# Expert feed-forward on one core: the absolute-value sum of a tile's result moves to another place in ScalarE's program

**Profile.** How to read it: one execution, slowest core, us unless ns; L and a number is a source line. 1 busy time by engine, 2 the same in 40 slices (tenths; PEclk the granted TensorE clock), 3 DMA queues, 4 the chain that set the end, 5 groups by cost and what they waited for, 6 DMA issues and landing times. The chain is left out here.

```text
span 5140.5 us, 96713 instructions
## 1 busy us (share of the span) xinstructions
PE 4214.8 (82%) x33202; PEld 3422.8 (67%) x33202; DVE 2782.8 (54%) x5709; ACT 2165.2 (42%) x3576; POOL 1309.1 (25%) x1237
## 2 busy tenths in 40 slices
PE   7988888995299888898777769999999999997333
PEld 5666666663266666666666758888888888886222
DVE  1799999998333333333466664555555555543222
ACT  2355555553222212112222246666666656664222
POOL 0255555555311111111255510000000000001565
PEclk7999999997576766766655579999999999998555
DMA  3455555552477777778344443434434434333777
GB/s 107 135 161 161 168 161 171 169 166 75 112 177 186 185 189 189 192 193 191 119 138 141 145 140 132 149 128 136 145 128 143 137 128 147 134 132 115 249 240 241
DMA packets 529746, 803.76 MB, mean 156 GB/s; under 512 B 51803, under 2 KB 381373, under 8 KB 524341
## 3 DMA queue, kind: packets, MB, share of 16 engines
q1 hardware_dynamic: 421764, 497.21, 33.0%
q0 software_dynamic: 54000, 171.49, 10.1%
q10 hardware_dynamic: 53696, 131.29, 8.8%
HBM read 502.35 MB, written 297.47 MB: 156 GB/s over the span
## 5 line engine op out<-in xcount | busy, mean ns | idle before, releaser
L1538 DVE TENSOR_TENSOR h_split<-HM,h_split 128x512 fp32r<-128x512 f32 x568 | 386.9, 692 | 555.1 <-ACT h_split L1502 555.1
L1440 PE MATMUL psY<-w_split,h_split 128*128 128x256 f32 x2272 | 637.8, 281 | 0.0
L1441 PE MATMUL psY<-w_split,h_split 128*128 128x256 f32 x2272 | 631.8, 278 | 0.0
L1442 PE MATMUL psY<-w_split,h_split 128*128 128x256 f32 x2272 | 631.7, 278 | 0.0
L1520 ACT ACTIVATE HM<-psH,b_sb 128x512 f32<-128x512 f32 x568 | 389.2, 685 | 554.9 <-PE psH L1442 546.0
L435 DVE SCALAR_TENSOR_TENSOR psF<-XL,dw_sb,psF 128x512 f32<-128x512 f32 x768 | 547.2, 747 | 15.2 <-PE psF L397 13.9
L1440 PE MATMUL psH<-x_split,w_split 128*128 128x512 f32 x1136 | 453.5, 399 | 59.4 <-ACT HM L1520 51.3
L773 PE MATMUL psA<-KT,SEL 96*128 96x96 bf16 (+2 forms) x3072 | 484.2, 325 | 10.6 <-DMA KT<-taps_t 10.5
L1427 POOL DMA_DIRECT2D ye<-Y x71 | 54.3, 764 | 1649.2 <-DVE Y L1565 1602.2
L665 DVE COPY A<-psA 120x384 f32<-120x384 f32 (+2 forms) x384 | 197.2, 513 | 496.7 <-PE psA L773 496.3
L1442 PE MATMUL psH<-x_split,w_split 128*128 128x512 f32 x1136 | 447.5, 394 | 0.0
(11 more groups left out here) (177 smaller groups left out, 8090.9 us busy)
## 6 DMA issues: line engine op xcount, KB each, us to landing
w_sb<-in_w SPq DMA_DIRECT2D x142, 1024.0 KB, 8.2
V<-v_pad SPq DMA_DIRECT2D x880, 96.0 KB
taps_t<-KB SPq DMA_DIRECT2D x64, 768.0 KB, 3.7
KT<-taps_t ACTq DMA_DIRECT2D x144, 288.0 KB, 7.5
xe<-zero ACTq DMA_DIRECT2D x40, 1024.0 KB
p_XR<-xe SPq DMA_DIRECT2D x71, 512.0 KB, 4.6
ye<-Y POOLq DMA_DIRECT2D x71, 512.0 KB, 4.4
X<-in_x SPq DMA_DIRECT2D x64, 512.0 KB, 5.2
```

The costliest lines, as they stand in the source:

```text
L1440: nc.tensor.matmul(out, a[0], b[0], start=start, stop=False)
L1441: nc.tensor.matmul(out, a[0], b[1], start=False, stop=False)
L1442: return nc.tensor.matmul(out, a[1], b[0], start=False, stop=stop)
L1538: return nc.vector.tensor_tensor(part, whole, high, ALU.subtract)
```

**Starting point.**

- median of 3 runs: 5145.77 us (5141.76 to 5145.84)
- profiled execution, its own time: 5142.09 us
- its span: 5140.5 us
- TensorE busy, whole span: 4214.8 us (82%)
- ScalarE busy, whole span: 2165.2 us (42%)
- 3600 to 4000 us: TensorE busy, granted clock: 387.79 us, 1.00
- 3600 to 4000 us: ScalarE busy: 250.85 us
- 3600 to 4000 us: VectorE busy: 208.17 us

**Computes.**

```python
B, L, D, F, E = (8, 8192, 256, 1024, 8)     # widths of the experts; here T = 8 x 4096 tokens
idx = jnp.argmax(probs, axis=-1)            # the expert of each token
buf = jnp.zeros((E, C, D)).at[idx, pos_safe].set(x, mode='drop')
hmid = jax.nn.relu(jnp.einsum('ecd,edf->ecf', buf, w1) + b1[:, None, :])
ybuf = jnp.einsum('ecf,efd->ecd', hmid, w2) + b2[:, None, :]
...
y = jnp.nan_to_num(y, nan=0.0, posinf=10000.0, neginf=-10000.0)
```

**Change tried.** In ScalarE's program the call `absolute(j, 1 - s)`, which sums the absolute values of the previous tile's Y, moves from between the ReLUs of blocks 0 and 1 to behind the weight copies at the end of the tile. The copy of block m - 1 keeps its place. VectorE's write of Y in tile j now waits for j sums in place of j + 1.

```diff
                     nc.scalar.activation(HM[:, m % HB], psH[:, m % 2], ACT.Relu, bias=B1[:, s, m:m + 1]) \
                         .then_inc(h_out, 1)
-                    if m == 0:
-                        absolute(j, 1 - s)
-                    else:
+                    if m > 0:
                         high_hidden(j, m - 1)
                 high_hidden(j, FC - 1)
                 if not last:
                     columns(j + 1)
                     high_weights(j + 1, 1 - s, i + s)
+                absolute(j, 1 - s)
...
-                dve.wait_ge(abs_out, j + 1)
+                dve.wait_ge(abs_out, j)
                 nc.vector.tensor_tensor(Y[:, s], psY[:, :, :C], B2[:, s].unsqueeze(1).broadcast_to([P, NT, C]), ALU.add) \
```

**Effect.** The edit saved 1.7% of the run time.

The changed kernel took 5063.66 us (4 runs, 5048.59 to 5074.18) against 5145.81 us (4 runs, 5141.76 to 5152.65), a ratio of 0.9831 with a 95% interval of 0.9809 to 0.9852. The profiled execution took 5048.59 us, with a span of 5047.0 us.

The account below looks back on a forecast made before the run. TensorE was taken to set the pace in the expert stage, stopping only before each tile's fourth hidden block. Removing 0.82 us in each of 71 tiles gives 5145.8 - 58 = 5088 us, range 5076 to 5106 us.

Parts of the forecast that it names:

- the one that the forecast named: Expert stage: ScalarE's wait for GpSimd's addition, then absolute values, delay the second ReLU; TensorE loses 0.82 us before the fourth hidden block.
- The second ReLU frees the buffer in time, and no new stop appears: Second ReLU starts about 3210.0, ends by 3210.7, before TensorE reaches 3211.15; later ScalarE keeps up with each block.
- The sum fits into ScalarE's idle time at the tile's end: After the weight copies, ScalarE idles 6.89 us before the next tile's first ReLU; the sum's 1.25 us fit.
- A gain of 0.82 us in each of 71 tiles, 58 us: Expert stage: TensorE's stop before each tile's fourth hidden block disappears, 0.82 us for each of 71 tiles, 58 us.
- the forecast range: Whole kernel's time after the change: between 5076 and 5106 us, around 5088 us; faster 0.95.

**Why the gain was larger than forecast.**

The main cause is the one that the forecast named. Between the first two ReLUs of a tile ScalarE first waited for GpSimd (0.9 to 1.1 us) and then summed (1.06 us to the next ReLU), the second ReLU came 1.26 us later than after the change in the even tile read (1.43 us in the odd tile after it), and TensorE stopped ahead of its fourth hidden block until the PSUM buffer was free. The change removed every such stop: 69.8 us in tiles 1 to 69 of the profiled execution, none after. The rest of the gain in these tiles, 14.0 us, is matmuls that ran at a longer step, that is, whose starts lay further apart.

**The second ReLU frees the buffer in time, and no new stop appears: right.** With the change the block that used to be held up starts 0.23 us after the matmul before it, in every tile from the second on, and a tile takes 22.76 us.

**The sum fits into ScalarE's idle time at the tile's end: right.** It left 5.86 us of idle time; with 4.3 us more work put behind it the kernel still took 5049 us.

**A gain of 0.82 us in each of 71 tiles, 58 us: the term that was mis-sized.** It was read from one gap between two starts, in one tile, an even one. The stop measured 1.01 us on average (69.8 us in 69 tiles), and 71 times that is 72 us, which by itself gives 5074 us, already below the forecast range of 5076 to 5106 us. Two things were missed. The matmul after the restart also came late, 0.34 us after its predecessor in place of 0.23, so the even tile lost 0.93 us. And odd tiles lost 1.09 us, because VectorE's write of Y, on which store, addition and sum follow, started 0.36 us after the tile's first hidden matmul in place of 0.20; two even tiles, in which GpSimd issued its store later still (2.89 us after the first hidden matmul, against 2.09 us in the even tile read), lost 1.73 us. The periods of the first ReLU would have shown that tiles differ: from the tile read on they were 23.68, 23.86, 23.70 and 24.30 us, the longest of them with an output phase at the long step, and the one that was used was the shortest.

**Nothing was forecast for the speed of matmuls themselves: a missing term.** Before, 27 of 69 output phases (the 96 matmuls of a tile by the second weights) ran at a step of 0.1178 us in place of 0.1134, at a granted clock of 1.00 in both, 0.41 us each; with the hidden blocks after them that is 14.0 us, and in another execution of the same kernel 26.0 us. The three profiled executions of the changed kernel, and the one with more work at the tile's end, had no such output phase in these tiles. So 70 us of stops and 14 us of long steps make 84 us, beside a measured difference of 83.25 us over these tiles of the two profiled executions. The medians differ by 82 us; how that splits is not shown, since most of the executions behind them left no profile.

**The range was too narrow.** It left 12 us for a larger gain than 58 us. The mis-sized stop alone needed 14 us, and a second source had no room at all.

What made the stop was the wait and the sum in a row, not either alone. With the sum left in its place and GpSimd adding before its store, the kernel took 5069 us; with the wait left and the sum moved, 5066 us; with 2.1 us of other work in that place, 5136 us, the time of the kernel before. The room follows from these: ReLUs late by 0.25 us stopped nothing; one late by 1.26 us delayed the start of TensorE's next block by 0.82 us and, with the late second step, cost 0.93 us, which leaves 0.44 us until that start is late and 0.33 us until time is lost. The bare wait fits that: a ReLU late by 0.41 us left the block's start in place and cost 0.04 us at the step behind it. A sum in the middle of the blocks, where a copy also stands between two ReLUs, stopped TensorE for 0.40 us per tile (27.7 us).

GpSimd's addition at 3209.89 stood behind the store issued at 3209.11, though the sum that it added was there a tile earlier (by 3187.6), and putting it ahead of the store removed the wait. The order fits the Trainium skill ("TensorE: Matmul & The Clock Gate", the paragraph on engine queue depths), which has GpSimd as strictly first in, first out on each of its cores.

Two things stay open. What starts a long step isn't settled: it came without a stop (23 output phases with GpSimd adding first), without the sum in its old place (34 with other work there), in even tiles or in odd ones, and in different numbers in two executions of one kernel (27 and 51). It was absent in the four profiles of kernels with the sum at the tile's end and nothing between the ReLUs; but with the sum behind the fifth block's ReLU, and nothing between the first two, all 69 output phases had it. So that the 14 us belong to the change rests on its three profiles and on the one with more work at the tile's end, and not on a known mechanism. And the changed kernel's times spread from 5040 to 5083 us; in its profiled executions the experts' tiles took the same time, and the difference lay ahead of them and, by up to 3 us, behind them.

**What to carry to other kernels.**

Ask of each piece of work on a side engine how late the next consumer may be, and add up the waits and the work that stand in a row ahead of it: here 0.9 us of waiting and 1.06 us of work each stopped TensorE for next to nothing (3.9 us and 0 us in 69 tiles), and together cost 1 us per tile. An addition queued behind a store on GpSimd made the wait, so the order on a third engine was worth nearly as much as the move (5069 us against 5055 us, timed side by side). When a gain is sized from one tile of a loop, compare the periods of several tiles first, odd and even apart, and take starts until the pace is regular again, not the listed idle time of matmuls alone.

**What the runs showed of the hardware.**

- TensorE's steps between matmuls had two lengths at one granted clock of 1.00: 0.1134 or 0.1178 us with 256 columns, 0.2288 or 0.2335 us with 512. The two differ by about 0.0045 us per matmul at both sizes. From its thirteenth matmul on the step of an output phase did not change, and in all twelve profiles each tile's hidden blocks started at the step of the output phase before them. A stop ahead of the fourth block ended a long step in every tile of the kernel before; the shorter stop ahead of the seventh, with the sum in the middle of the blocks, did not, and in that execution all 69 output phases ran at the long step (42 us with the hidden blocks).
- The idle time listed before a matmul reads low: 0.65 us where the stop cost 0.93 us, and nothing at all where it cost 0.40 us (the sum in the middle of the blocks). Weight loads, listed with 0.19 us, do show that stop: 38.9 us of idle time in 71 tiles, where starts give 27.7 us in 69. The Trainium skill ("Perfetto Trace Analysis", the section on tensor engine instructions) says that the profiler estimates a matmul's end from the instruction's size and does not observe it. The traces agree: hidden matmuls are listed with 0.39 us while they start 0.23 us apart, so a gap shorter than the overlap leaves no idle time in the list.
